# Laying out two expert weights in 512-byte pieces, with two loads for the second

## The chip, the cores and the metric

One core of a Trainium2 chip runs the kernel. The metric is the device time of one execution in microseconds. SyncE (SP) issues most DMAs, GpSimd (POOL) issues the indirect ones, and all of them run on the core's 16 DMA engines.

## The reference, cut to what matters

Cross attention with a residual comes first, then a mixture of experts over 8192 tokens of 256 numbers. The change lies in the second part: each of 64 experts has up to 128 rows (tokens that chose it), and two float32 weights of 1 MB each.

```python
x = x + xattn(layernorm(x), ctx, ...)          # B=32, S=256, D=256
# the experts: E=64, C=128 rows each, H=1024
logits = xf @ gate_w + gate_b; top_l, top_i = top_k(logits, 3); gates = softmax(top_l)
buf[e, pos] = xf[tok]                          # pos: place of the token in its expert
h = gelu(einsum('ecd,edh->ech', buf, w1) + b1[:, None, :])
y = einsum('ech,ehd->ecd', h, w2) + b2[:, None, :]
out[tok] += y[fe, pos] * gate * (pos < C)
```

`w1` is (64, 256, 1024), `w2` is (64, 1024, 256), both float32.

## The kernel before

It is written engine by engine, with semaphores, and has two stages. The first runs over 32 batches: attention, the norms, and the routing, which ends in a table of token numbers for each expert and in `rows_dram`, the normed rows with their gates, 320 numbers (1280 bytes) each. It stores and loads through DRAM too: `q_parts` and `k_parts` are stored to `q_dram` and `k_dram` in pieces of 256 bfloat16 numbers (512 bytes, L362), `rows` in pieces of 1280 bytes (L395), and `ctx` is loaded in rows of 192 float32 numbers (768 bytes, L383), `x` in rows of 1 KB (L380, L387).

The second stage runs over the 64 experts, four to a turn of a loop (`RING` = 4), each with its own buffers `w1r`, `w2r`, `b2r` and `gx` of the ring. For expert e:

- SyncE loads `w1[e]` (L415, once TensorE has finished `expert_in` of e - 4, semaphore `h_p`) and `w2[e]` and `b2[e]` (L423, L424, once `expert_out` of e - 4 is done, `y_p`, and GpSimd has read `b2r`, `b2g_s`). `load_group` issues `load_in(e + 1)` ahead of `load_out(e)`. The weights of experts 0 to 3 are loaded while the last batches of attention run (`preload`).
- GpSimd gathers the 128 token rows from `rows_dram` into `gx` by an indirect DMA (L1219) and scatters the results, with addition, onto `out` (L1241). Its order is `bias(e)`, `gather(e + 3)`, `scatter(e)`; a scatter waits for the one before it to land (`y_out`).
- TensorE runs `expert_in(e)` (L675, `w1r` as the stationary side in blocks of 128 by 128), then `expert_turn(e + 1)`, the transpose of the gathered rows (L664, waits for `gx_in`), then `expert_out(e - 1)` (L687, `w2r` as the moving side, 256 columns).
- VectorE copies the turned rows (L1052) and makes the result from `y` (L1068); ScalarE applies the gelu (L826).

TensorE waits for the weights by `w1_in` and `w2_in`; GpSimd's `bias` waits for `w2_in` as well, because `b2r` is counted on it. `w1r` holds for each partition (row of D within a half) four blocks of [2 halves, 256], `w2r` eight rows of 256.

Of the kernel before, what the change touches and what calls it, by code (L numbers as in the profile page):

```python
# [40 lines left out]
P = 128  # L41
NB, S, D = 32, 256, 256
M, DC = 256, 192
NH, HD = 16, 16
E, CAP, HID, TOPK = 64, 128, 1024, 3
# [3 lines left out]
NK = D // P  # L49
# [12 lines left out]
RING = 4  # L62
NJ = HID // P
DMA = 16
# [22 lines left out]
def wait(engine, semaphore, value):  # L87

    if not isinstance(value, int) or value > 0:
        engine.wait_ge(semaphore, value)  # L90
# [21 lines left out]
def build(nc, x, ctx, q_w, q_b, kv_w, kv_b, proj_w, proj_b, gate_w, gate_b, w1, b1, w2, b2, out):  # L112
# [3 lines left out]
    with ExitStack() as stack:  # L116
        def sb(name, shape, dtype=F32):
            return stack.enter_context(nc.sbuf_tensor(name, shape, dtype))
# [7 lines left out]
        def sems(name, n=2):  # L126
            return [sem(f"{name}{i}") for i in range(n)]
# [80 lines left out]
        borrowed = sb("borrowed", [E, P])  # L208
        slot_tok = sb("slot_tok", [P, E], U32)
        b1T = sb("b1T", [P, NJ, E])  # L210
        w1r = [sb(f"w1r{r}", [P, HID // D, NK, D]) for r in range(RING)]
        w2r = [sb(f"w2r{r}", [P, NJ, D]) for r in range(RING)]
        b2r = [sb(f"b2r{r}", [P, D]) for r in range(RING)]
        idx = [sb(f"idx{r}", [P, 1], U32) for r in range(RING)]
        idx_out = [sb(f"idx_out{p}", [P, 1], U32) for p in range(2)]
# [13 lines left out]
        hT, gxT, b2g, y = [], [], [], []  # L229
# [16 lines left out]
        y_all = [bank[:].rearrange("p a t -> p (a t)")[:, 0:D] for bank in (wd_ps, av_ps)]  # L246
# [34 lines left out]
        w1_in, w2_in = sems("w1_in", RING), sems("w2_in", RING)  # L281
# [6 lines left out]
        def settle(engine):  # L288

            engine.sem_inc(pace, 1)  # L290
# [10 lines left out]
        def _(sp):  # L301
# [64 lines left out]
            def iteration(pair, odd):  # L366
# [6 lines left out]
                if isinstance(b1_.n, int) and b1_.n >= NB:  # L373
                    for e in preload[b1_.n - NB]:
                        load_in(e, e)
                        load_out(e, e)
# [33 lines left out]
            def load_in(e, r):  # L410

                if not isinstance(e, int) or e >= RING:
                    wait(sp, h_p, (e - RING) * 2 + 2)
                    settle(sp)
                sp.dma_start(w1r[r][:], w1[e].rearrange("(c p) (s n) -> p s c n", p=P, n=D)).then_inc(w1_in[r], DMA)  # L415

            def load_out(e, r):

                if not isinstance(e, int) or e >= RING:
                    wait(sp, y_p, e - RING + 1)  # L420
                    wait(sp, b2g_s, e - RING + 1)
                    settle(sp)
                sp.dma_start(w2r[r][:], w2[e].rearrange("(j p) n -> p j n", p=P)).then_inc(w2_in[r], DMA)  # L423
                sp.dma_start(b2r[r][:], b2[e].partition_broadcast(P)).then_inc(w2_in[r], DMA)  # L424

            def load_group(use, final=False):

                for r in range(RING):
                    if r < RING - 1:
                        load_in(use * RING + r + 1, r + 1)  # L430
                    elif not final:
                        load_in(use * RING + RING, 0)
                    load_out(use * RING + r, r)
# [15 lines left out]
        def _(pe):  # L449
            mm, tr = nc.tensor.matmul, nc.tensor.transpose  # L450
# [188 lines left out]
            for j in range(NJ):  # L639
                last = tr(st_ps[0][:].rearrange("p a t -> p (a t)")[:, j * E:(j + 1) * E],  # L640
                          b1n[:, j * P:(j + 1) * P], ident[0:E, 0:E])
            last.then_inc(b1_p, 1)

            for c in range(NK):
                last = mm(st_ps[1][:, 0], vb_cols[:, c, :], wp[:, c, :], start=(c == 0), stop=(c == NK - 1))
# [21 lines left out]
            def expert_in(use, r):  # L667

                e, p = use * RING + r, r % 2
                wait(pe, gxT_s, e + 1)  # L670
                wait(pe, w1_in[r], use * DMA + DMA)
                wait(pe, h_s, (e - 1) * NJ)
                for j in range(NJ):
                    for c in range(NK):
                        last = mm(h_ps[p][j // 4][:].rearrange("p a t -> p (a t)")[:, (j % 4) * CAP:(j % 4 + 1) * CAP],  # L675
                                  w1r[r][:, j // 2, c, (j % 2) * P:(j % 2 + 1) * P], gxT[p][:, c, :], start=(c == 0), stop=(c == NK - 1))
                    if j % 4 == 3:
                        last.then_inc(h_p, 1)

            def expert_out(use, r):  # L680

                e, p = use * RING + r, r % 2
                wait(pe, h_s, e * NJ + NJ)
                wait(pe, w2_in[r], use * (2 * DMA) + 2 * DMA)
                wait(pe, y_s, e - 1)
                for j in range(NJ):
                    last = mm(y_all[p], hT[p][:, j, :], w2r[r][:, j, :], start=(j == 0), stop=(j == NJ - 1))  # L687
                last.then_inc(y_p, 1)

            def group(use, first=False, final=False):  # L690

                if first:
                    expert_turn(0, 0)
                for r in range(RING):
                    expert_in(use, r)
                    if r < RING - 1:
                        expert_turn(use, r + 1)
                    elif not final:
                        expert_turn(use + 1, 0)
                    if r > 0:  # L700
                        expert_out(use, r - 1)
                    elif not first:
                        expert_out(use - 1, RING - 1)
# [11 lines left out]
            with pe.Fori(1, E // RING - 1) as use:  # L715
                group(use)
            group(E // RING - 1, final=True)
            expert_out(E // RING - 1, RING - 1)


# [372 lines left out]
        def _(pool):  # L1093
# [128 lines left out]
            def bias(use, r):  # L1222

                e, p = use * RING + r, r % 2
                wait(pool, gcol_s, e + 1)
                wait(pool, w2_in[r], use * (2 * DMA) + 2 * DMA)
                wait(pool, y_s, e - 1)
                settle(pool)
                g.tensor_scalar(b2g[p], b2r[r][:], gcol[p][:], 0.0, ALU.mult, ALU.add).then_inc(b2g_s, 1)  # L1229
                wait(pool, y_out, (e - 1) * DMA)  # L1230
                settle(pool)
                g.tensor_copy(idx_out[p][:], slot_tok[:, bass.ds(e, 1)]).then_inc(idx_out_s, 1)  # L1232
# [11 lines left out]
            def group(use, final=False):  # L1244

                for r in range(RING):
                    bias(use, r)
                    if r == 0:
                        gather(use, RING - 1)
                    elif not final:  # L1250
                        gather(use + 1, r - 1)
                    scatter(use, r)
# [31 lines left out]
```

## Time and profile before

| | |
|---|---|
| median of 3 runs | 1345.68 us (1339.83 to 1353.41) |
| the profiled execution | 1342.33 us, span 1340.6 us |
| granted clock, mean | 0.978 |
| TensorE busy | 1227.4 us (92%) |
| VectorE, ScalarE, GpSimd busy | 754.0, 667.6, 718.9 us |
| DMA | 271,070 packets, 281.49 MB, 210 GB/s over the span |

The profile is one execution. Busy time is time in which an instruction of an engine runs; TensorE's is modelled, since its matmuls are pipelined, and each float32 matmul appears as two records. The DMA share is the mean busy share of the 16 DMA engines; the time of packets that overlap in an engine adds up, so it can exceed 1. A time "to landing" runs from a DMA's issue to the increment of its semaphore.

### The profile page before, as it was taken

Reading aid. Unit: us, or ns where it says so; the run is one execution under the profiler, and the core shown is the slowest. Engines: PE = TensorE matmul, PEld = TensorE weight load, DVE = VectorE, ACT = ScalarE, POOL = GpSimd, SP = SyncE. Lnnn points to the kernel's source line nnn. Section 1 sums busy time; section 2 is a strip of 40 time slices with the busy share of each in tenths; the row PEclk is TensorE's granted clock in tenths of the full one; section 3 lists DMA queues with packets and bytes.
Section 4 is the critical chain, followed back from the end, with each engine's and each line's share of the span. In section 5 each row is a group of like instructions: output and inputs, shape, how many; then the busy total and the mean of one; then the engine's idle time right before and its main releaser. Section 6 shows DMA issues by size and latency. Waiting matters only on the chain. (4 is left out here: it accounts for less than half of the span.)

```text
span 1340.6 us, 34774 instructions
## 1 busy us (share of the span) xinstructions
PE 1227.4 (92%) x10195; PEld 1018.4 (76%) x10195; DVE 754.0 (56%) x2355; ACT 667.6 (50%) x1636; POOL 718.9 (54%) x1201
## 2 busy tenths in 40 slices
PE   3689999999999999999999984999999999999997
PEld 2467777777777777777777753889988888888887
DVE  3468888989898988989898883111111111111111
ACT  4267666676767667676666651332322233223222
POOL 4236666676766666666767334344444444444443
PEclk9899999999999999999999985999999999999999
DMA  4646555565646565665656363999999999999993
GB/s 117 144 106 168 153 167 157 155 175 148 176 138 174 147 170 148 168 162 155 175 141 161 110 226 122 291 321 327 324 322 317 337 310 333 313 323 319 318 315 66
DMA packets 271070, 281.49 MB, mean 210 GB/s; under 512 B 17200, under 2 KB 256432, under 8 KB 271024
## 3 DMA queue, kind: packets, MB, share of 16 engines
q1 hardware_dynamic: 258736, 262.04, 65.0%
q0 software_dynamic: 12288, 18.88, 6.4%
q8 instruction: 23, 0.38, 0.1%
q14 instruction: 23, 0.19, 0.0%
HBM read 227.90 MB, written 52.43 MB: 209 GB/s over the span
## 5 line engine op out<-in xcount | busy, mean ns | idle before, releaser
L879 DVE TENSOR_REDUCE mx<-sm_ps 128x2 f32<-128x512 f32 x512 | 340.3, 682 | 64.5 <-PE sm_ps L462 62.0
L754 ACT ACTIVATE prob<-st_ps 128x512 f32<-128x512 f32 x512 | 293.0, 594 | 55.8 <-PE st_ps L472 53.7
L1241 POOL DMA_INDIRECT out<-prob,idx_out x64 | 102.9, 1608 | 236.6 <-DVE gcol L1060 144.4
L462 PE MATMUL sm_ps<-k_stack,q_stack 96*128 96x256 bf16 x1024 | 201.7, 280 | 27.6 <-DMA k_stack<-k_dram 25.6
L472 PE MATMUL st_ps<-q_stack,k_stack 98*128 98x256 bf16 x1024 | 197.1, 274 | 0.5 <-ACT prob L754 0.5
L826 ACT ACTIVATE prob<-st_ps,b1c 128x128 f32<-128x128 f32 x256 | 73.2, 369 | 176.2 <-PE st_ps L675 176.2
L826 ACT ACTIVATE prob<-sm_ps,b1c 128x128 f32<-128x128 f32 x256 | 73.1, 369 | 168.1 <-PE sm_ps L675 168.1
L462 PEld LDWEIGHTS sm_ps<-k_stack,q_stack 96*128 96x128 bf16 x1024 | 81.5, 99 | 80.3 <-issue 44.8
L485 PE MATMUL av_ps<-prob,v_ones 128*32 128x256 f32 x2048 | 139.6, 391 | 0.0
L675 PEld LDWEIGHTS sm_ps<-prob,w1r 128*128 128x128 f32 x1024 | 121.2, 194 | 2.5 <-DVE prob L1052 0.9
L675 PE MATMUL sm_ps<-prob,w1r 128*128 128x128 f32 x1024 | 121.5, 278 | 0.5 <-DVE prob L1052 0.5
L675 PEld LDWEIGHTS st_ps<-prob,w1r 128*128 128x128 f32 x1024 | 119.3, 192 | 2.4 <-DVE prob L1052 0.8
L675 PE MATMUL st_ps<-prob,w1r 128*128 128x128 f32 x1024 | 119.6, 275 | 0.5 <-DVE prob L1052 0.5
L687 PE MATMUL av_ps<-w2r,prob 128*128 128x256 f32 x512 | 116.8, 381 | 0.0
L687 PE MATMUL wd_ps<-w2r,prob 128*128 128x256 f32 x512 | 116.6, 381 | 0.0
L472 PEld LDWEIGHTS st_ps<-q_stack,k_stack 98*128 98x128 bf16 x1024 | 99.3, 98 | 16.5 <-ACT prob L754 1.9
L687 PEld LDWEIGHTS av_ps<-w2r,prob 128*128 128x128 f32 x512 | 94.8, 190 | 12.8
L687 PEld LDWEIGHTS wd_ps<-w2r,prob 128*128 128x128 f32 x512 | 94.7, 190 | 12.2
L485 PEld LDWEIGHTS av_ps<-prob,v_ones 128*32 128x32 f32 x2048 | 54.0, 110 | 50.0 <-issue 22.0
L1105 POOL TENSOR_SCALAR q_parts<-left 128x512 bf16<-128x512 f32 x32 | 19.8, 620 | 107.1 <-DVE left L860 107.1
L1052 DVE COPY prob<-tab_bank 128x256 f32<-128x256 f32 x32 | 13.6, 425 | 106.2 <-PE tab_bank L664 106.2
L1068 DVE SCALAR_TENSOR_TENSOR prob<-wd_ps,gcol,prob 128x256 f32<-128x256 f32 x32 | 15.5, 483 | 101.3 <-PE wd_ps L687 67.6
(157 smaller groups left out, 2316.3 us busy)
## 6 DMA issues: line engine op xcount, KB each, us to landing
w1r<-in_L_ffn_w SPq DMA_DIRECT2D x64, 1024.0 KB, 7.9
w2r<-in_L_ffn_w SPq DMA_DIRECT2D x64, 1024.0 KB, 5.7
q_dram<-q_parts SPq DMA_DIRECT2D x32, 384.0 KB, 2.8
k_dram<-k_parts SPq DMA_DIRECT2D x32, 384.0 KB, 3.2
q_stack<-q_dram SPq DMA_DIRECT2D x64, 192.0 KB, 3.5
k_stack<-k_dram SPq DMA_DIRECT2D x64, 192.0 KB, 3.2
rows_dram<-rows SPq DMA_DIRECT2D x32, 320.0 KB, 2.5
xb<-in_x SPq DMA_DIRECT2D x32, 256.0 KB, 3.7
```

Source lines behind the costliest of these rows:

```text
L462: last = mm(sm_ps[h % 2][:, t], q_stack[p][0:ROWS, h, t * P:(t + 1) * P], k_stack[p][0:ROWS, h, :], start=True, stop=True)
L472: last = mm(st_ps[h % 2][:, c], k_stack[p][0:ROWS_M, h, c * P:(c + 1) * P], q_stack[p][0:ROWS_M, h, :], start=True, stop=True)
L485: last = mm(av_ps[32 * j:32 * (j + 1), quad % 2], v_ones[b.parity][:, c, 4 * quad + j, :], prob[quad % 2][:, j, c, :], start=(c == 0), sto ...
L675: last = mm(h_ps[p][j // 4][:].rearrange("p a t -> p (a t)")[:, (j % 4) * CAP:(j % 4 + 1) * CAP], w1r[r][:, j // 2, c, (j % 2) * P:(j % 2 ...
L687: last = mm(y_all[p], hT[p][:, j, :], w2r[r][:, j, :], start=(j == 0), stop=(j == NJ - 1))
L754: nc.scalar.activation(prob[quad % 2][:, s % 4], st_ps[s % 2][:], ACT.Exp, scale=float(HD) ** -0.5).then_inc(prob_s, 1)
L826: nc.scalar.activation(hT[p][:, j, :], h_ps[p][j // 4][:].rearrange("p a t -> p (a t)")[:, (j % 4) * CAP:(j % 4 + 1) * CAP], ACT.Gelu, bia ...
L879: v.tensor_reduce(mx[b1_.parity][:, :, s], sm_ps[s % 2][:], AX.X, ALU.max).then_inc(mx_s, 1)
L1052: v.tensor_copy(gxT[p].rearrange("p c t -> p (c t)"), gxT_all[p]).then_inc(gxT_s, 1)
L1068: v.scalar_tensor_tensor(y[p], y_all[p], gcol[p][:], b2g[p], ALU.mult, ALU.add).then_inc(y_s, 1)
L1105: g.tensor_scalar(parts[:, order[1]], left[:], 0.0, 1.0, ALU.add, ALU.mult).then_inc(done, 1)
L1241: g.indirect_dma_start(out_rows[:, :], bass.IndirectOffsetOnAxis(ap=idx_out[p][:], axis=0), y[p], None, compute_op=ALU.add).then_inc(y_out ...
```

## The change

`w1r` becomes [partition, 8 blocks, 2 halves, 128]: a piece that is contiguous on both sides is now 128 numbers, 512 bytes, instead of 256, 1 KB. `w2r` becomes [partition, 2 column halves, 8, 128], loaded by two DMAs, one for each half of the columns. The bytes, and what TensorE computes with them, stay. TensorE reads `w1r` in the same blocks of 128 columns, and `w2r` as two runs of 128 columns, 1024 numbers apart. The waits on `w2_in` count three DMAs instead of two.

```diff
-        w1r = [sb(f"w1r{r}", [P, HID // D, NK, D]) for r in range(RING)]
-        w2r = [sb(f"w2r{r}", [P, NJ, D]) for r in range(RING)]
+        w1r = [sb(f"w1r{r}", [P, NJ, NK, P]) for r in range(RING)]
+        w2r = [sb(f"w2r{r}", [P, NK, NJ, P]) for r in range(RING)]
...
-                sp.dma_start(w1r[r][:], w1[e].rearrange("(c p) (s n) -> p s c n", p=P, n=D)).then_inc(w1_in[r], DMA)
+                sp.dma_start(w1r[r][:], w1[e].rearrange("(c p) (s n) -> p s c n", p=P, n=P)).then_inc(w1_in[r], DMA)
...
-                sp.dma_start(w2r[r][:], w2[e].rearrange("(j p) n -> p j n", p=P)).then_inc(w2_in[r], DMA)
+                for c in range(NK):
+                    sp.dma_start(w2r[r][:, c], w2[e].rearrange("(j p) n -> p j n", p=P)[:, :, c * P:(c + 1) * P]).then_inc(w2_in[r], DMA)
...
-                                  w1r[r][:, j // 2, c, (j % 2) * P:(j % 2 + 1) * P], gxT[p][:, c, :], start=(c == 0), stop=(c == NK - 1))
+                                  w1r[r][:, j, c, :], gxT[p][:, c, :], start=(c == 0), stop=(c == NK - 1))
...
-                wait(pe, w2_in[r], use * (2 * DMA) + 2 * DMA)
+                wait(pe, w2_in[r], use * (3 * DMA) + 3 * DMA)
...
-                    last = mm(y_all[p], hT[p][:, j, :], w2r[r][:, j, :], start=(j == 0), stop=(j == NJ - 1))
+                    last = mm(y_all[p], hT[p][:, j, :], w2r[r][:, :, j, :], start=(j == 0), stop=(j == NJ - 1))
...
-                wait(pool, w2_in[r], use * (2 * DMA) + 2 * DMA)
+                wait(pool, w2_in[r], use * (3 * DMA) + 3 * DMA)
```

SyncE's instructions in its loop over the experts, one of the four experts of a turn, before:

```order
L415 DMA w1r2<-in_L0_ffn_w1 128x8x256
L423 DMA w2r1<-in_L0_ffn_w2 128x8x256
L424 ISA
L424 DMA b2r1<-in_L0_ffn_b2 128x256
L90 ISA
```

And the same place in the changed kernel:

```order
L415 DMA w1r2<-in_L0_ffn_w1 128x16x128
L424 DMA w2r1<-in_L0_ffn_w2 128x8x128
L424 ISA
L424 DMA w2r1<-in_L0_ffn_w2 128x8x128
L425 ISA
L425 DMA b2r1<-in_L0_ffn_b2 128x256
L90 ISA
```

Nothing changes its place; one DMA is issued more between `w1` and `b2`, and the shapes are those of the pieces.

## Rows read from the trace of the kernel before

**Rows 1.** The page, part 2: the span in 40 slices, and the DMA packets.
```profile
PE   3689999999999999999999984999999999999997
...
PEclk9899999999999999999999985999999999999999
DMA  4646555565646565665656363999999999999993
...
DMA packets 271070, 281.49 MB, mean 210 GB/s; under 512 B 17200, under 2 KB 256432, under 8 KB 271024
```

**Rows 2.** Windows: stretch, length, busy us by engine, clock, DMA share, GB/s.
```profile
900.00:1000.00 100.00, 95.30 (x650) 88.82 (x649) 16.02 (x52) 29.74 (x104) 44.40 (x65) 1.00 1.02 323
...
1200.00:1300.00 100.00, 92.68 (x616) 85.33 (x617) 15.22 (x49) 28.36 (x100) 44.41 (x65) 1.00 1.01 319
```

**Rows 3.** Waits of TensorE, 850 to 1320 us: total, times, longest.
```profile
PE tab_bank L664 <- DMA xb<-rows_dram,idx: 7.9, 7, 1.7
PE wa_ps L664 <- DMA xb<-rows_dram,idx: 7.2, 7, 1.6
PE tab_bank L664 <- DMA xr<-rows_dram,idx: 6.9, 8, 1.6
PE wa_ps L664 <- DMA xr<-rows_dram,idx: 3.0, 4, 1.0
```

**Rows 4.** Waits of SyncE's queue, 850 to 1320 us.
```profile
SPq L290 <- PE av_ps L687: 108.8, 30, 6.3
SPq L290 <- PE wd_ps L687: 96.3, 29, 4.6
SPq L290 <- PE sm_ps L675: 60.8, 28, 2.5
SPq L290 <- PE st_ps L675: 58.1, 28, 2.3
```

**Rows 5.** Timeline: start, duration, engine, line, and in brackets idle before.
```profile
842.01 3.62 PE L687 MATMUL wd_ps<-w2r,prob 128*128 128x256 f32 x16
...
1005.42 3.62 PE L687 MATMUL av_ps<-w2r,prob 128*128 128x256 f32 x16
1008.88 3.73 PE L675 MATMUL st_ps<-prob,w1r 128*128 128x128 f32 x32
...
1012.67 3.62 PE L687 MATMUL wd_ps<-w2r,prob 128*128 128x256 f32 x16
...
1013.84 1.02 POOL L1219 DMA_INDIRECT xb<-rows_dram,idx  x1 [0.83 <-POOL idx L1216]
...
1021.55 0.44 PE L664 MATMUL tab_bank<-ident,xb 128*128 128x128 f32 x2 [1.69 <-DMA xb<-rows_dram,idx]
1021.87 3.71 PE L687 MATMUL av_ps<-w2r,prob 128*128 128x256 f32 x16
...
1329.50 3.62 PE L687 MATMUL av_ps<-w2r,prob 128*128 128x256 f32 x16
```

**Rows 6.** The gathers (line 1219), 900 to 1300 us.
```profile
DMA to landing us min/median/max: 5.4/6.4/7.8
```

**Rows 7.** Timeline: a gather before the experts' weight loads begin.
```profile
829.43 0.99 POOL L1219 DMA_INDIRECT xb<-rows_dram,idx  x1 [0.84 <-POOL idx L1216]
```

**Rows 8.** Windows of SyncE: stretch, length, clock, DMA share, GB/s.
```profile
831.00:832.00 1.00, 0.50 0.59 164
...
776.00:779.00 3.00, 1.00 1.09 386
26.00:27.00 1.00, 1.00 1.00 292
789.00:789.50 0.50, 1.00 1.00 356
1005.50:1020.00 14.50, 1.00 1.07 343
...
89.50:90.50 1.00, 1.00 1.10 339
```

**Rows 9.** The page, part 6: DMA issues, size of each, us to landing.
```profile
w1r<-in_L_ffn_w SPq DMA_DIRECT2D x64, 1024.0 KB, 7.9
w2r<-in_L_ffn_w SPq DMA_DIRECT2D x64, 1024.0 KB, 5.7
```

**Rows 10.** Windows, columns as in rows 8, around the start of the experts.
```profile
818.00:819.00 1.00, 0.50 0.20 70
...
821.00:822.00 1.00, 0.50 0.00 0
822.00:823.00 1.00, 0.50 0.75 270
...
839.50:842.50 3.00, 1.00 0.99 344
842.50:844.50 2.00, 1.00 0.33 39
```

**Rows 11.** The two load lines: issue durations in ns, min/median/max.
```profile
L415 SPq DMA_DIRECT2D w1r<-in_L_ffn_w x64: 607/617/736, 771.3 to 1295.7; - x64
...
L423 SPq DMA_DIRECT2D w2r<-in_L_ffn_w x64: 372/384/2457, 772.1 to 1308.2; - x64
```

## The prediction

> **What bounds the kernel now.** I read the page first. Its span falls into two stages that the 40 slices separate at about slice 25: attention and routing, and from about 838 us the 64 experts. In the second stage the DMA digits stand at 9 and TensorE's at 9 too, at a granted clock of 9 (full speed, the 2.4 GHz level) [rows 1]. The change touches only the experts' weights, so the second stage is read closely.
>
> The windows show both candidates for the bound side by side: between 900 and 1300 us TensorE is busy 93 to 95% and the DMA share is 1.01 to 1.02 [rows 2]. The waits of TensorE say which of them it feels. All it waits for there are the gathers of token rows, 25.0 us in 26 waits (7.9 + 7.2 + 6.9 + 3.0); no wait for `w1r` or `w2r` is in the list [rows 3]. SyncE, which issues the weight loads, waits for TensorE to free a buffer, 324 us (108.8 + 96.3 + 60.8 + 58.1) over some 57 experts, 5.7 us each [rows 4]. So the weights come as early as the ring of four lets them, about three experts ahead.
>
> The timeline gives the size of a period. Without a stall `expert_out` starts at 1005.42 and next at 1012.67: 7.25 us is TensorE's floor. The next turn of gathered rows stood idle 1.69 us until a gather had landed, so `expert_out` started only at 1021.87 [rows 5]. The first starts at 842.01 and the last at 1329.50: 63 periods in 487.5 us, 7.74 each, of which 63 x 7.25 = 456.8 is floor and 30.7 is stall [rows 5].
>
> Why the gather is late: it is issued at 1013.84, and TensorE wanted it at 1021.55 - 1.69 = 1019.86, so it has 6.0 us [rows 5]; its landing takes 5.4 to 7.8, median 6.4 [rows 6]. With an empty queue it is quick: issued at 829.43, its data pass in 831 to 832 (164 KB), within 2.6 us [rows 7, 8]. The other 3.8 us are weight packets ahead of it. So the DMA engines are felt today only through this latency. How near are they to being the bound themselves? In two experts without a stall, 1005.5 to 1020, their share was 1.07 at 343 GB/s; a stretch of nothing but weight loads (776 to 779) shows 1.09 at 386 GB/s, a full queue [rows 8]. So 1.07/1.09 = 98% of 7.25 us, **7.1 us of DMA work per expert**. That is 0.15 us under TensorE's floor and 0.6 under the real period. A change that adds DMA work has very little room.
>
> **What the change does, step by step.**
>
> *Twice the packets.* `w1` and `w2` of an expert are 2 x 1024 KB = 2.097 MB [rows 9], now 2048 packets of 1 KB, after it 4096 of 512 B. At 386 GB/s they take 5.43 us. No load of 512 B stands in the trace; its price is bounded by three rows. Upper bound: the store of `q_parts` is cut into 512 B pieces and moves 292 GB/s at a share of 1.00, where the store of `rows`, with 1280 B pieces, moves 356 GB/s at the same share [rows 8]; so smaller pieces do cost, and by this row the weights take 7.18 us, 1.75 more. Lower bound: nothing, 386 GB/s. Between: the loads of `ctx` (768 B rows) and `x` (1 KB rows) mixed move 339 GB/s at a share of 1.10 [rows 8], which would be 6.19 us, 0.76 more. I take the 512 B row, but with the overlap that loads have and that store has not: 292 x 1.09 = 318 GB/s, 6.59 us, **1.16 more** (an estimate from these two rows). The DMA work per expert becomes 7.12 + 1.16 = 8.28 us (8.87 by the store row, 7.88 by the mixed row).
>
> *What that does to the end.* The four preloaded experts give a lead, so 8.28 is not simply set against 7.74. The loads of the second stage start moving at 839.5; between 842.5 and 844.5 the engines are two thirds idle, since the next buffer isn't free [rows 10], of which I keep 1 us. Sixty experts follow, and of the last ones' scatters some 3 us come after the last weight. So the last weight is there at 839.5 + 1 - 3 + 60 x work = 837.5 + 496.8 = 1334.3, landed a microsecond later, and the last `expert_out` starts at 1335 instead of 1329.5: **+6 us**. Break-even is at work of (1328.5 - 837.5)/60 = 8.18 us, that is weights at 323 GB/s. By the store row it is 837.5 + 532.2 + 1 = 1370.7, +41; by the mixed row 1311, and the loads aren't the bound.
>
> *The gathers under a queue that never empties.* Today each stall lets the queue run down. With 8.28 us of work against a TensorE that asks every 7.7, weight packets stand ahead of every gather and scatter. One loop (out, result, scatter, bias, gather, turn, out) spans two experts, so a landing longer by d costs d/2 per expert. From the median of 6.4 to about 6.9 (the range goes to 7.8 [rows 6]) that is 0.25 x 60 = 15 us on TensorE's line. The end is the later of the two lines, +6 and +15, and they are not independent, since a slower TensorE asks for less. I take **+12**.
>
> *A rule against it.* The row above is 292 GB/s for 512 B pieces. The Trainium skill, DMA: Bandwidth & Descriptors, in "Why small descriptors are slow (HBM only)", charges each packet about 3 cycles beside its 32-byte beats: 19 cycles for 512 B and 35 for 1 KB. That would turn 386 GB/s into 386 x 35/38 = 356, 5.90 us, work of 7.59 and no bound by bandwidth; by it the first rival below holds.
>
> *One more DMA per expert.* SyncE issues `w2` twice: 0.38 us more, and `w1` with 16 pieces instead of 8 at 0.62 now [rows 11], at worst twice that. About 1 us per expert, hidden under the 5.7 us that SyncE waits [rows 4]; a preloading SyncE has nothing urgent behind it either. Nothing on the path. Without that cover it would be 60 us.
>
> *TensorE reads `w2r` in two runs of 128.* No row shows two runs. At worst each run costs like a matmul of its own: 32 records of 128 columns take 3.73 us, 117 ns each, 16 of 256 take 3.62, 226 each [rows 5], so 16 x (234 - 226) = 0.13 us, 8 us in all; I take 0, since columns alone explain both. `w1r` is still read in runs of 128.
>
> *Preloads.* Four experts' loads lengthen by 1.16 us each beside the end of attention. The last of them leave the queue at about 818.2, and it then stands empty until 822, when `rows` is stored [rows 10]: hidden. The waits for 48 instead of 32 are counts only.
>
> Sum: +12 us on the profiled execution, 1342.3 (span 1340.6): 1354. The median of the three runs lies 3.4 us above that execution, so 1345.7 + 12 = **1358**.
>
> **The rivals.**
>
> *The engines keep up (no change).* If loads of 512 B run at 323 GB/s or more, the DMA line ends by 1329.5, and the gathers' landing stays, since packets ahead of them come to the same bytes. For it: loads with 768 B rows among them hold 339. Against it: 292 for the one row of 512 B pieces [rows 8]. Time 1346.
>
> *Faster: the gather gets through sooner.* If what stands ahead of a gather in an engine is a number of packets and not of bytes, halving them shortens the 3.8 us by 1 - 6.59/(2 x 5.43) = 39%, 1.5 us; it lands at 4.9, inside its 6.0, and the 30.7 us of stall go. The engines' line then decides: at 318 GB/s nothing is won, and from 339 (work 7.88, last weight 1311) it gives 1329.5 - 1311 = 18 us: 1327. For it: a gather at an empty queue needs only 2.6 us. Against it: it needs two things at once.
>
> *Hard bound (slower by much).* Loads cost what the store row shows, or gathers and contention come on top: +41 or more, 1387. TensorE would then wait for `w1r` and `w2r` by name.
>
> **How the numbers follow.** Forecast (the queue is just the bound, +3 to +25) 0.36; engines keep up 0.27; hard bound 0.21; gather sooner 0.16. About 1% is what a measurement of this kernel can tell from no change: 13.5 us, just above my +12. Slower by over 1%: half the forecast's case, a tenth of the second, and the third, 0.42. Faster: 0.17. Same: 0.41. The sign leans to slower, but the likeliest case straddles the 1% line. Range: from the faster rival at its price (1327) to the hard bound with 5 us more, 1392. The forecast's own range is 1349 to 1371.
>
> **What would show it.** In the profile of the changed kernel: packets up by 64 x 2048 = 131,000; the DMA share at or above 1.05 all through 900 to 1300 and the GB/s no higher than 322; a window of preloads alone near 318 GB/s (right), under 300 (hard bound) or over 340 (rivals one and two). The landing of `w1r` growing from 7.9 us toward 15 and more shows a backlog; a wait of TensorE for `w1r` or `w2r` shows the bound. The forecast is wrong if the gathers' median landing falls below 6.0, or if unstalled periods are longer than 7.25 us (the two-run read).

## The result, and the profile after

The change made the kernel faster by 0.9%: 1333.3 us (median of 20 runs, 1328.8 to 1343.0) against 1347.3 (20 runs, 1339.3 to 1354.5), ratio 0.991, 95% interval 0.989 to 0.993. The forecast was 12 us more; it is 14 us less (1347.3 - 1333.3). The ratios here and below leave out executions that lie more than 1.5% above the fastest of the same kernel, none of them here. The profiled execution took 1335.9 us, span 1334.2.

The page of the changed kernel: part 2, with the lines that answer to [rows 1], part 4, the chain that ended last, and from part 6 the landing of `w1r`:

```profile
PE   3689999999999999999999984999999999999997
...
DMA  4535656565656556565655456899999999999994
GB/s 116 146 102 160 157 159 175 146 174 143 172 144 170 156 157 175 144 172 148 170 144 160 130 157 193 230 308 323 324 321 331 328 325 323 333 319 332 335 329 106
DMA packets 403167, 281.50 MB, mean 211 GB/s; under 512 B 18224, under 2 KB 388528, under 8 KB 403120
...
DMA 26%; PE 6%; issue 4%; POOL 1%; POOLq 1%; DVE 1%; ACT 0%; DVEq 0%
...
w1r<-in_L_ffn_w SPq DMA_DIRECT2D x64, 1024.0 KB, 7.1
```

There are 132,097 packets more, and the stage of the experts moves bytes faster, not slower. The windows, as in [rows 2], and a stretch of nothing but preloads with 512-byte packets, as in [rows 8]:

```profile
900.00:1000.00 100.00, 99.25 (x666) 91.85 (x665) 16.04 (x52) 29.74 (x104) 45.44 (x66) 1.00 1.12 323
...
1200.00:1300.00 100.00, 97.47 (x653) 89.59 (x652) 16.04 (x52) 29.73 (x104) 44.93 (x66) 1.00 1.13 332
...
780.00:783.00 3.00, 1.00 1.15 347
```

The share rose from 1.02 to 1.12, and the rate rose a little with it (322 to 327 GB/s over 900 to 1300). Packets overlap more in an engine when they are short (1.15 with a full queue of short loads, where 1 KB loads show 1.09). TensorE is busier, 96 to 99%. Its waits, as in [rows 3], and SyncE's, as in [rows 4], then GpSimd's, all from 850 to 1320 us:

```profile
PE wa_ps L665 <- DMA xb<-rows_dram,idx: 5.6, 10, 1.5
PE tab_bank L665 <- DMA xb<-rows_dram,idx: 3.8, 5, 1.3
PE wa_ps L665 <- DMA xr<-rows_dram,idx: 2.4, 5, 1.4
PE tab_bank L665 <- DMA xr<-rows_dram,idx: 1.5, 3, 0.7
```

```profile
SPq L290 <- PE av_ps L688: 6.4, 4, 2.8
SPq L290 <- PE wd_ps L688: 4.8, 4, 2.7
SPq L290 <- PE sm_ps L676: 0.9, 1, 0.9
```

```profile
POOL out L1242 <- DMA out<-prob,idx_out: 161.3, 47, 4.7
POOL out L1242 <- DVE gcol L1061: 53.1, 13, 12.4
```

In the kernel before, GpSimd waited for its own scatters like this:

```profile
POOL out L1241 <- DMA out<-prob,idx_out: 43.8, 11, 6.2
```

Three readings. TensorE's waits for gathers fell from 25.0 to 13.3 us, and there is still none for `w1r` or `w2r`. SyncE no longer waits for TensorE (12 us instead of 324). And GpSimd now waits 161 us for its own scatters (43.8 before). The timeline shows the last two, and below it stands the landing of the scatters (line 1242) from 900 to 1300 us:

```profile
1003.38 1.61 POOL L1242 DMA_INDIRECT out<-prob,idx_out  x1 [3.77 <-DMA out<-prob,idx_out]
...
1006.60 1.02 POOL L1220 DMA_INDIRECT xb<-rows_dram,idx  x1 [0.83 <-POOL idx L1217]
...
1010.31 0.62 SPq L415 DMA_DIRECT2D w1r<-in_L_ffn_w  x1
1010.85 1.61 POOL L1242 DMA_INDIRECT out<-prob,idx_out  x1 [3.23 <-DMA out<-prob,idx_out]
1011.12 3.97 SPq L424 DMA_DIRECT2D w2r<-in_L_ffn_w  x2
...
1012.03 0.43 PE L665 MATMUL wa_ps<-ident,xb 128*128 128x128 f32 x2 [0.23 <-DMA xb<-rows_dram,idx]
1012.30 3.65 PE L688 MATMUL wd_ps<-w2r,prob 128*128 128x256 f32 x16
...
1015.28 2.24 SPq L425 DMA_DIRECT2D b2r<-in_L_ffn_b  x1
```

```profile
DMA to landing us min/median/max: 5.6/6.7/7.8
```

The gather issued at 1006.60 fed the turn at 1012.03, which had waited for it by 0.23: it landed in 5.4 us, where the median was 6.4 [rows 6]. From the issue of a gather to the turn that uses it (860 to 1320 us) the median is 5.7 us over 59 turns, and 6.8 over 58 before. Scatters follow each other at 7.47 us (1003.38 to 1010.85), each as soon as the one before has landed, which takes a median of 6.7. And SyncE's three issues of `w2` and `b2` take 6.2 us of the period, where one `w2` took 0.38 [rows 11]. A period is now 7.60 us: `expert_out` first starts at 844.14 and last at 1323.00, 478.9 us for 63 periods, 8.6 less than the 487.5 of [rows 5]; the stage began 2.1 us later, so the spans differ by 6.4. The profiled execution of before is among its faster ones and that of the changed kernel among its slower ones, which is why the medians show 14.

The weights are nearer to being the bound than TensorE's waits show. These are SyncE's issues of `b2` for experts 5 and 60, and TensorE's `expert_out` of the same two, in the changed kernel:

```profile
858.07 1.69 SPq L425 DMA_DIRECT2D b2r<-in_L_ffn_b  x1
...
1284.61 2.11 SPq L425 DMA_DIRECT2D b2r<-in_L_ffn_b  x1
```

```profile
881.54 3.62 PE L688 MATMUL av_ps<-w2r,prob 128*128 128x256 f32 x16
...
1305.27 3.62 PE L688 MATMUL wd_ps<-w2r,prob 128*128 128x256 f32 x16
```

The lead of the weights is 23.5 us for expert 5, 19.9 for expert 20 (976.42 to 996.34) and 20.7 for expert 60, where the kernel before has 26 to 28. SyncE, held at its issues, fell some 6 us behind in the first 20 experts and then kept pace, so the lead was enough here to the end.

### The profile page after: what moved, and what is told of

Read it like the earlier page. It is cut to its first block and busy times, and to the rows that moved or that the text cites. A ratio compares the mean times of both kernels' runs of the same rounds, so it can differ in the third digit from the quotient of the medians.

```text
span 1334.2 us, 34950 instructions
## 1 busy us (share of the span) xinstructions
PE 1231.1 (92%) x10195; PEld 1018.9 (76%) x10195; DVE 753.7 (56%) x2355; ACT 667.5 (50%) x1636; POOL 719.0 (54%) x1201
## 5 line engine op out<-in xcount | busy, mean ns | idle before, releaser
L1106 POOL TENSOR_SCALAR q_parts<-left 128x512 bf16<-128x512 f32 x32 | 19.9, 620 | 110.6 <-DVE left L861 110.6
L1053 DVE COPY prob<-wa_ps 128x256 f32<-128x256 f32 x32 | 13.6, 425 | 103.4 <-PE wa_ps L665 103.4
```

The costliest lines, as they stand in the source:

```text
L1053: v.tensor_copy(gxT[p].rearrange("p c t -> p (c t)"), gxT_all[p]).then_inc(gxT_s, 1)
L1106: g.tensor_scalar(parts[:, order[1]], left[:], 0.0, 1.0, ALU.add, ALU.mult).then_inc(done, 1)
```

## The experiments

All ratios are to the kernel before, on the same chip, with 95% intervals. Periods are counted as in the prediction, from the first to the last `expert_out`, divided by 63.

**Which weight's packets bring it?** First w1 alone:

```diff
-        w1r = [sb(f"w1r{r}", [P, HID // D, NK, D]) for r in range(RING)]
+        w1r = [sb(f"w1r{r}", [P, NJ, NK, P]) for r in range(RING)]
```

> Only w1 is laid out in pieces of 512 bytes; w2 stays as before (1 KB pieces, one DMA). Theory P (small packets let the gathers through: an indirect packet takes turns with a weight packet, so shorter weight packets shorten the gather): half of the packets are short, so about half of the gain, 0.995 of the time before, gathers landing near 5.9 us where before has 6.4. Theory S (the gain comes from SyncE being held back while it issues, which paces the loads): w2 and b2 issues take more than 1 us each only when w1's 2048 packets stand ahead of them; also about half. Theory W (the two DMAs of w2 do it): nothing, 1.000.

Measured 1.002 (0.998 to 1.006), but this ratio leaves out six of 12 runs, which spread over 31 us (1341 to 1372); the median of all 12 is 1358.1 against 1347.6, 0.8% more. So there is no gain, and half of the time a loss. In the profiled execution, the fastest of the 12, gathers land at a median of 6.5 us. Short packets of `w1` bring nothing, against theory P in its general form. Then w2 alone:

```diff
-        w2r = [sb(f"w2r{r}", [P, NJ, D]) for r in range(RING)]
+        w2r = [sb(f"w2r{r}", [P, NK, NJ, P]) for r in range(RING)]
```

> Only w2 is in pieces of 512 bytes, by two DMAs; w1 as before. Theory P: the other half of the gain, 0.995. Theory W: the whole gain, 0.991. Together with the run of w1 alone the two ratios should multiply to the 0.991 of the whole change if the effect is one of packets.

Measured 0.988 (0.984 to 0.991): the whole gain, at least. The product of the two is 1.0022 x 0.9875 = 0.990, the ratio of the whole change, though it rests on the faster half of the runs of w1 alone. The gathers' landing and the DMA issues of this kernel, 900 to 1300 us:

```profile
DMA to landing us min/median/max: 4.0/5.6/7.4
```

```profile
w1r<-in_L_ffn_w SPq DMA_DIRECT2D x52, 1024.0 KB, 6.9
...
out<-prob,idx_out POOLq DMA_INDIRECT x53, 6.2
```

Gathers land at 5.6 instead of 6.4, inside the 6.0 they have, and scatters at 6.2. TensorE's waits for gathers come to 14.6 us. SyncE still waits 124 us for TensorE here, so its weights keep their lead.

**The extra DMA or the short packets?**

```diff
-                sp.dma_start(w2r[r][:], w2[e].rearrange("(j p) n -> p j n", p=P)).then_inc(w2_in[r], DMA)
+                for c in range(NK):
+                    rows_c = slice(c * NJ // NK, (c + 1) * NJ // NK)
+                    sp.dma_start(w2r[r][:, rows_c], w2[e].rearrange("(j p) n -> p j n", p=P)[:, rows_c, :]).then_inc(w2_in[r], DMA)
```

> w2 is loaded by two DMAs of four rows of 1 KB each, all pieces stay 1 KB: the extra DMA without the short packets. Theory P: no change, 1.000 (0.998 to 1.002), DMA share 1.02, gathers landing at 6.4. Theory W: 0.991 to 0.995. Theory S: SyncE isn't held back, no change.

Measured 1.000 (0.997 to 1.003): the extra DMA alone brings nothing. The short packets with one DMA for each weight, as an edit of the changed kernel:

```diff
-                for c in range(NK):
-                    sp.dma_start(w2r[r][:, c], w2[e].rearrange("(j p) n -> p j n", p=P)[:, :, c * P:(c + 1) * P]).then_inc(w2_in[r], DMA)
+                sp.dma_start(w2r[r][:], w2[e].rearrange("(j p) (c n) -> p c j n", p=P, n=P)).then_inc(w2_in[r], DMA)
```

> Both weights in pieces of 512 bytes, but w2 by one DMA: the short packets without the extra DMA. Theory P: the whole gain, 0.991. Theory W: no gain, 1.000. Theory S: the whole gain too, with the issue of w2 and b2 as long in sum as in the changed kernel (about 6 us per expert).

Measured 0.994 (0.990 to 0.997) with three of 12 runs left out, which reach from 1330 to 1357; not told apart from the change (0.989 to 0.993). And the same load in the kernel with only w2 short:

> Only w2 in pieces of 512 bytes, as in the run of w2 alone (0.9875), but by one DMA of 2048 packets. If the short packets do it: 0.985 to 0.990 again. If one DMA of 2048 packets is itself a burden, as the runs with such a DMA and their wide spread suggest (w1 alone, all short with one DMA each): 0.993 to 1.002, and single runs that differ by over 20 us.

Measured 0.994 (0.991 to 0.997), gathers at 5.9 us, scatters at 6.6. So the short packets of w2 are worth 0.6% by one DMA of 2048 and 1.2% by two of 1024; the two intervals just touch. The extra DMA seems to help, but only together with them.

**Was it w1's one long DMA that spoiled w1?**

```diff
-                sp.dma_start(w1r[r][:], w1[e].rearrange("(c p) (s n) -> p s c n", p=P, n=P)).then_inc(w1_in[r], DMA)
+                for c in range(NK):
+                    sp.dma_start(w1r[r][:, :, c], w1[e].rearrange("(c p) (s n) -> p s c n", p=P, n=P)[:, :, c]).then_inc(w1_in[r], DMA)
```

> Only w1 in pieces of 512 bytes, as in the run of w1 alone (1.002), but by two DMAs of 1024 packets. If the long DMA spoiled the gain there: 0.988 to 0.994 now and a spread like the others'. If short packets of w1 bring nothing because the gathers and scatters meet w2's packets: 1.000.

Measured 0.998 (0.995 to 1.002) without two of 12 runs at 1377 and 1379; the median of all 12 equals that of before. So the answer is no. Both weights so:

> All in pieces of 512 bytes, w1 by two DMAs as well. If the long DMA of w1 costs: better than the change, 0.982 to 0.988. If the bound after the change is the chain of scatters under a full queue: 0.990 as the change. SyncE's issues stay blocked for over 1 us each in both cases.

Measured 0.990 (0.985 to 0.994), as the change. TensorE's waits of this kernel (850 to 1320 us) name the next bound, and so does part 4 of its page:

```profile
PE sm_ps L677 <- DMA w1r<-in_L_ffn_w: 1.6, 3, 0.9
...
PE st_ps L677 <- DMA w1r<-in_L_ffn_w: 1.1, 3, 0.5
PE tab_bank L666 <- DMA xr<-rows_dram,idx: 1.1, 3, 0.8
PE wd_ps L689 <- DMA b2r<-in_L_ffn_b: 1.1, 3, 0.7
```

```profile
SPq 29%; issue 4%; PE 4%; DMA 1%; POOL 1%; DVE 0%; ACT 0%; POOLq 0%; ACTq 0%; DVEq 0%
```

All its waits for gathers come to 3.0 us, those for `w1r` and `b2r` to 4.7. A period is (1323.94 - 841.09)/63 = 7.66 us, from its first and last `expert_out`: the weights now come just in time. GpSimd's wait for its own scatters is down to 42.9 us, so here the scatters are not the bound; the chain that ended last runs through SyncE's issues, which hardly wait for TensorE. The mean of 7.66 hides two stretches. The lead of the weights shrinks from 24.0 us (expert 5) to 6.2 (expert 40: `b2` issued at 1135.95, `expert_out` at 1142.19) and then stays there. From expert 5 to 40 a period is (1142.19 - 878.39)/35 = 7.54 us, from 40 to 60 it is (1303.23 - 1142.19)/20 = 8.05, more than the 7.81 of the kernel before: the lead from the preloads pays for the gain, and a longer stage would lose it.

**Do the gathers set the time before?** GpSimd's gather moves ahead of its bias:

```diff
                 for r in range(RING):
-                    bias(use, r)
                     if r == 0:
                         gather(use, RING - 1)
                     elif not final:
                         gather(use + 1, r - 1)
+                    bias(use, r)
                     scatter(use, r)
```

> The kernel before, with GpSimd's gather of expert e + 3 issued ahead of its bias instead of behind it: the gather goes out about 1.1 us earlier after the scatter, nothing else changes. Theory G (the time before is set by the landing of the gathers, 6.4 us against the 6.0 it has): the 25 us that TensorE waits for gathers mostly go, periods of 7.3 to 7.4 us instead of 7.74, ratio 0.980 to 0.985. If TensorE's waits for gathers don't set the period: 1.000.

Measured 0.988 (0.985 to 0.991): less than the 0.980 to 0.985 of theory G, but clear of 1.000. So when the gathers come did set the time before, and an earlier gather with 1 KB packets is worth what the short packets are. That the waits themselves go isn't seen in this kernel: its profiled execution (span 1345.2) is the slowest of its runs (1327.5 to 1347.0), and TensorE still waits 23.8 us for gathers in it. In the changed kernel:

> The changed kernel with the same early gather. Theory G: the gathers now have slack, but the chain of scatters (6.7 us to land and 0.8 to issue the next, 7.5 us) stays: ratio to the kernel before 0.985 to 0.991, hardly better than the change alone, GpSimd's wait for its own scatters stays above 150 us. If the scatters aren't the bound after the change: 0.975 or less, the floor of 7.25 us.

Measured 0.989 (0.986 to 0.991): hardly better than the change alone, 0.991. GpSimd's waits there:

```profile
POOL out L1242 <- DMA out<-prob,idx_out: 178.4, 54, 3.9
```

The scatters, one behind the other, are a bound that slack for the gathers doesn't move (28% of the span, in the chain that ended last). The same with only w2 short:

> Only w2 in pieces of 512 bytes by two DMAs, with the early gather. Theory G with a scatter chain of 6.2 + 0.8 = 7.0 us, under TensorE's floor of 7.25: periods of 7.3 us, ratio 0.975 to 0.982, the fastest so far. If the gain of short packets and that of the early gather are the same gain: no better than the early gather alone.

Measured **0.978** (0.975 to 0.981), 1318.2 us: the fastest, better than both kernels. Waits of TensorE (850 to 1320 us), and the first and last `expert_out`:

```profile
PE tab_bank L665 <- DMA xb<-rows_dram,idx: 3.3, 5, 1.6
PE wa_ps L665 <- DMA xb<-rows_dram,idx: 0.7, 1, 0.7
```

```profile
844.36 3.62 PE L688 MATMUL wd_ps<-w2r,prob 128*128 128x256 f32 x16
...
1305.60 3.62 PE L688 MATMUL av_ps<-w2r,prob 128*128 128x256 f32 x16
```

(1305.60 - 844.36)/63 = 7.32 us a period, TensorE's floor being 7.25, and TensorE waits 4.0 us for gathers. The two gains add: 0.9779/0.9884 = 0.989 for the short packets on top.

**Do the scatters bound the changed kernel?**

```diff
-                g.indirect_dma_start(out_rows[:, :], bass.IndirectOffsetOnAxis(ap=idx_out[p][:], axis=0), y[p], None,
-                                     compute_op=ALU.add).then_inc(y_out, DMA)
+                g.indirect_dma_start(out_rows[:, :], bass.IndirectOffsetOnAxis(ap=idx_out[p][:], axis=0), y[p], None).then_inc(y_out, DMA)
```

> The changed kernel with scatters that write instead of add (the addition onto out is left out; every wait stays): a scatter packet costs the engines less. If the chain of scatters sets the period after the change: scatters land in 6.0 us or less instead of 6.7, periods near 7.3, ratio 0.975 to 0.983. If the gathers or the weights' rate set it: 0.989 to 0.991.

Measured 0.973 (0.968 to 0.978) without one of six runs, 1.8% under the change. Cheaper scatters bring what was expected of them: in the profiled execution, the slowest of the six, they land in 5.7 us, and TensorE waits 7.7 us for `w1r` and 2.8 for gathers. Since they also free the engines, the run shows that scatters cost the change this much, not by which of the two ways.

**The opposite: longer packets.**

```diff
-        w1r = [sb(f"w1r{r}", [P, HID // D, NK, D]) for r in range(RING)]
+        w1r = [sb(f"w1r{r}", [P, NK, HID]) for r in range(RING)]
```

> w1 in pieces of 4 KB (whole rows), w2 and all else as before: the opposite of the change for w1. Theory P (longer weight packets hold up the gathers, the slowest engine above all): gathers land later than 6.4, ratio 1.003 to 1.015, though the DMA share falls. Theory D (what counts is the DMA work per expert, and 4 KB pieces need less of it): 0.993 to 1.000.

Measured 1.018 (1.014 to 1.022): fewer, larger packets make the kernel slower. The window, the issues and the gathers' landing (line 1219) of that kernel, 900 to 1300 us:

```profile
900.00:1300.00 400.00, 361.51 (x2359) 331.93 (x2358) 57.96 (x188) 107.50 (x376) 161.39 (x237) 0.97 0.94 299
```

```profile
out<-prob,idx_out POOLq DMA_INDIRECT x47, 7.5
```

```profile
DMA to landing us min/median/max: 2.9/5.6/7.9
```

The share fell to 0.94, so the engines had room, and scatters take 7.5 us to land instead of 6.4. Theory P had the direction and the wrong DMA: the gathers land at a median of 5.6, earlier than the 6.4 of before, and yet TensorE waits 44.5 us for them, since a gather is issued behind a scatter that comes later. The scatters' latency is what costs here, as far as one trace shows. (The granted clock was 0.97 in this stretch; 3% of TensorE's 7.25 us are 0.2 us of a period that grew to (1364.77 - 844.10)/63 = 8.26.)

**Shorter still, and which half.** `w2` in pieces of 256 bytes by four DMAs:

> w2 in pieces of 256 bytes by four DMAs of 1024 packets, w1 as before. Extrapolated from rows (386 GB/s at 1 KB, 347 at 512 bytes, so 42 and 24 ns a packet and engine, some 14 at 256 bytes) w2 takes 3.6 us instead of 2.7 and the DMA work per expert rises to 8.0 us, above the floor of 7.25: the weights' rate is the bound, TensorE waits for w1r or w2r, ratio 1.01 to 1.04. If short packets help more the shorter they are and bandwidth isn't the bound: 0.985 or less.

Measured 1.069 (1.066 to 1.072). Gathers land in 4.4 us, scatters in 5.6, the shortest of all, and the kernel is slow, since TensorE now waits for weights:

```profile
PE wd_ps L688 <- DMA b2r<-in_L_ffn_b: 13.5, 8, 2.5
PE av_ps L688 <- DMA b2r<-in_L_ffn_b: 12.7, 9, 2.8
...
PE st_ps L676 <- DMA w1r<-in_L_ffn_w: 8.2, 11, 2.5
```

A period is (1425.51 - 839.15)/63 = 9.3 us, with `expert_out` at those times, where 8.0 was expected. The extrapolation's 14 ns a packet were too few, or the issue itself takes the time: SyncE is at its issues for 8.6 us of a period of 9.3 (0.61 + 6.90 + 1.11, from 1016.12 on), and the DMA share is 1.04, under the 1.15 of a full queue of 512-byte loads. No run parts the two. The last two runs make only one half of `w2`'s rows short, the half that is issued first, or the other:

```diff
+                    if hf == SHORT:
+                        dst = dst.rearrange("p (c j n) -> p c j n", c=NK, n=P)
+                        src = src.rearrange("p j (c n) -> p c j n", n=P)
```

> w2 by two DMAs of four rows each: the first in pieces of 512 bytes, the second in pieces of 1 KB; w1 as before. Theory Q (what counts are the packets that stand right ahead of the gather when it is issued, the last of w2): no gain, 0.998 to 1.002. Theory R (any short packets of w2 help in proportion): half the gain of w2 alone, 0.994.

Measured 0.995 (0.993 to 0.997), TensorE's waits for gathers 20.7 us.

> The same with the halves exchanged: the second DMA of w2, issued last, is in pieces of 512 bytes. Theory Q: most of the gain of w2 alone, 0.988 to 0.992, gathers landing below 6.0 us. Theory R: 0.994, the same as with the first half short.

Measured 1.007 (1.004 to 1.009), TensorE's waits for gathers 31.5 us against 25.0 before. The first half alone gains 0.5%, the last half alone loses 0.7%; both gain 1.2%. Theory Q falls, R fits the first only.

## Why the prediction was wrong

*What bounds the kernel before.* Right: the earlier gather took 1.2% off with nothing else changed. One size is a little off: the last of the 63 steps, 1326.04 to 1329.50, is only 3.46 us, so the 62 full periods are 7.81 us each and the stall is 34.5 us (484.0 - 62 x 7.25) instead of 30.7.

*Twice the packets.* This is the first step that failed: "318 GB/s, 6.59 us, 1.16 more" was too large. Loads of 512 bytes run at 347 GB/s with a full queue, so two weights take 2.097/0.347 = 6.04 us, 0.61 more, and the DMA work is 7.12 + 0.61 = 7.73, under the break-even of 8.18. I scaled the store row by the overlap's share. The overlap is worth more for shorter packets: the share is 1.15 at 512 bytes and 1.09 at 1 KB. The mixed row (339) was the nearest. By the Trainium skill, DMA: Bandwidth & Descriptors, "Why small descriptors are slow (HBM only)", with about 3 cycles a packet, the estimate was 356; the trace's 347 lies nearer to it than to my 318. With the true price the line of the engines ends at 837.5 + 60 x 7.73 + 1 = 1302, and the "+6" falls away. The form of the sum was right, and the work is close to the bound: 7.73 us an expert stand against periods of 7.72 from expert 20 to 60 ((1305.27 - 996.34)/40), and in the run with both weights by two DMAs, where TensorE waits for the weights once their lead is gone, they take 8.05.

*The gathers under a queue that never empties.* This is the step that turned the forecast, and it failed by its sign. It put +15 us on TensorE's line for a landing of 6.9; gathers land in 5.6 with w2 short, and in the changed kernel TensorE's waits for them fell by 12 us. The engines were busier (a share of 1.12 instead of 1.02) and the gathers were quicker. For `w2`, the gathers' landing goes with the length of its packets: 4.4 us at 256 bytes (in periods of 9.3 us), 5.6 at 512, 6.4 at 1 KB. The landing of `w1r` didn't grow toward 15 either; it fell from 7.9 to 7.1.

*One more DMA per expert.* "Hidden under SyncE's wait" came true for the time but not as described. The issues don't take 0.4 us more, they take 6.2 us in all and use up the whole wait. SyncE is held at the issue, already in the preload, where two loads of `w2` took 4.05 us behind one `w1`. It cost the change nothing that its waits show, but it leaves no room: in the run with both weights by two DMAs these issues are 29% of the span in the chain that ended last.

*Two runs of `w2r`* cost nothing: the group of 16 records still takes 3.62 us, and a period without a stall 7.25. *Preloads*: the stage begins 2.1 us later in the profiled executions; one pair of executions doesn't tell whether that is the preloads.

*The rivals.* The faster one happened. Both of its conditions held: a rate over 339 and gathers that land inside 6.0 us. It promised 18 us, the medians show 14, but by luck in part: it had the gathers at 4.9 us and all the stall gone, where they take some 5.7 and TensorE still waits 13.3 us for them. It had 0.16. Its reason, a count of packets ahead of the gather, is not confirmed: `w1`'s short packets do nothing, and of `w2`'s the last half, alone, harms. What took the place of the gathers as the bound, the chain of scatters at 6.7 + 0.8 us with the weights' 7.7 us close beside it, was not among my rivals.

*What stays open*: why w1's packets don't count, and why the last half of w2's is worse than none. The order of issue against the gathers and scatters may matter, but no run separates it.

## What to carry to other kernels

Where a small DMA on the critical path shares the engines with a bulk stream that has slack, the bulk stream's packet length is a latency knob: try 512 bytes beside 1 KB, stream by stream, as long as the bulk stream's work per period stays under the period itself; a lead from preloads hides it for a while when it doesn't. First look whether the small DMA can simply be issued earlier; here that gave as much, and both together 2.2%. Price a new packet size by a load of the nearest size, not by a store.

## What the runs showed of the hardware that was not expected

- Loads with a full queue: 386 GB/s at 1 KB with a share of 1.09, and 347 at 512 bytes with 1.15; stores of 512 bytes reach 292 with 1.00. By these shares loads overlap in an engine and stores don't; the windows of the stores are at most 1 us long.
- A share of 1.02 was not a full DMA system: the change ran at 1.12.
- SyncE's issue is held up in the changed kernel: 1.3 to 3.6 us for one DMA of `w2` (1024 packets) between 900 and 1300 us, where a DMA of as many packets took 0.38 before. With two DMAs of 1 KB pieces it stays at 0.38, so it goes with the packets that stand ahead, not with the count of DMAs.
- Packets of 4 KB for `w1` made the kernel 1.8% slower at a DMA share of 0.94, with scatters that land in 7.5 us instead of 6.4.
- Runs of three kernels with a short-packet `w1` spread widely: 31 us (w1 alone, one DMA), 44 us (1334.6 to 1378.9; w1 alone, two DMAs) and 27 us (all short, one DMA each), where before spreads over 15, the change over 14 and the kernel with both weights by two DMAs over 14. No run tells why.
